# A two-layer residual RNN: input projections of 16 steps in PSUM banks of their own, recurrent matmuls at fixed addresses

**Profiler page.** One profiled execution on the slowest core, in us unless ns is written; L12 is line 12 of the kernel. 1 busy time (PEld: TensorE's weight loads), 2 busy tenths in 40 slices (PEclk: granted clock), 3 DMA queues, 4 the chain that ended last, 5 costly groups with the idle time before them and its releaser, 6 DMA issues.

```text
span 3786.1 us, 358116 instructions
## 1 busy us (share of the span) xinstructions
PE 3754.1 (99%) x148480; PEld 3741.7 (99%) x148480; DVE 2407.5 (64%) x16422; ACT 2040.3 (54%) x16401; POOL 447.0 (12%) x1550
## 2 busy tenths in 40 slices
PE   7999999999999999999999999999999999999999
PEld 7999999999999999999999999999999999999999
DVE  6666666666666666666666666666666666666665
ACT  4555555555555555555555555555555555555554
POOL 1111111111111111111111111111111111111111
PEclk9999999999999999999999999999999999999999
DMA  3000000000000000000000000000000000000000
GB/s 135 0 0 0 0 0 0 0 0 0 22 0 0 0 0 0 0 0 0 0 22 0 0 0 0 0 0 0 0 0 22 0 0 0 0 11 0 6 3 4
DMA packets 3968, 21.23 MB, mean 6 GB/s; under 512 B 472, under 2 KB 1008, under 8 KB 3312
## 3 DMA queue, kind: packets, MB, share of 16 engines
q1 hardware_dynamic: 3952, 20.99, 1.4%
HBM read 12.60 MB, written 8.39 MB: 6 GB/s over the span
## 4 chain that ended last, share of the span: by engine, by line
PE 99%; DVE 0%; issue 0%; ACT 0%; DMA 0%; POOL 0%; SPq 0%; POOLq 0%; ACTq 0%
PE Z L405 86%; PE Z L384 11%; PE Z L378 1%; ACT h_wide L266 0%; ACT h_chunk L268 0%; DVE h_wide L362 0%; DVE z_sum L354 0%; DMA w_f_x<-wx 0%; DVE w_part_h L310 0%; DVE w_part_x L310 0%; DVE b_tmp L298 0%; DVE b_part L301 0%; DVE b_rest L303 0%; ACT w_part_x L254 0%; SPq L130 0%
## 5 line engine op out<-in xcount | busy, mean ns | idle before, releaser
L405 PE MATMUL Z<-h_wide,w_part_h 128*128 128x32 f16 x131072 | 3365.5, 176 | 15.7 <-DVE h_wide L362 9.4
L405 PEld LDWEIGHTS Z<-h_wide,w_part_h 128*128 128x128 f16 x131072 | 3322.3, 96 | 17.6 <-DVE h_wide L362 10.8
L266 ACT ACTIVATE h_wide<-z_sum 128x4 f16<-128x4 f32 x8192 | 1638.5, 200 | 1739.4 <-DVE z_sum L354 1739.4
L362 DVE TENSOR_TENSOR h_wide<-h_chunk,h_wide 128x4 f16<-128x4 f32 x8192 | 1349.4, 165 | 826.0 <-ACT h_chunk L268 711.4
L354 DVE TENSOR_REDUCE z_sum<-Z 128x4 f32<-128x8 f32 x8192 | 1338.3, 163 | 545.8 <-PE Z L405 429.0
L268 ACT ACTIVATE h_chunk<-z_sum 128x4 f32<-128x4 f32 x8192 | 1553.6, 190 | 0.0
L384 PE MATMUL Z<-x_part,w_part_x 128*128 128x32 f16 x16384 | 500.0, 176 | 0.0
L208 POOL TENSOR_TENSOR x_part<-X,h_chunk 128x64 f16<-128x64 f32 x256 | 82.4, 322 | 3191.2 <-ACT h_chunk L268 3191.2
L384 PEld LDWEIGHTS Z<-x_part,w_part_x 128*128 128x128 f16 x16384 | 458.7, 96 | 0.0
L378 PE MATMUL Z<-b_select,b_part 128*128 128x32 f16 x1024 | 180.4, 176 | 13.4 <-DVE b_part L301 9.4
L186 POOL TENSOR_TENSOR x_part<-X,x_part 128x64 f16<-128x64 f16 (+1 forms) x512 | 164.9, 322 | 117.1 <-POOL x_part L191 46.6
(11 more groups left out here) (13 smaller groups left out, 4.5 us busy)
## 6 DMA issues: line engine op xcount, KB each, us to landing
X<-x_t SPq DMA_DIRECT2D x1, 8064.0 KB, 27.6
out_t<-X SPq DMA_DIRECT2D x3, 2048.0 KB, 7.5
w_f_x<-wx SPq DMA_DIRECT2D x4, 512.0 KB, 4.4
w_f_h<-wh SPq DMA_DIRECT2D x4, 512.0 KB, 5.6
out_t<-X SPq DMA_DIRECT2D x1, 1024.0 KB, 4.3
out_t<-X SPq DMA_DIRECT2D x1, 512.0 KB, 2.7
out_t<-X SPq DMA_DIRECT2D x1, 256.0 KB, 2.0
X<-x_t SPq DMA_DIRECT2D x1, 128.0 KB, 3.9
```

Of the source, the lines that this page charges most:

```text
L266: nc.scalar.activation(h_part[l][:, half(h), HI, :], z_sum[l][:, half(h), :], ACT.Tanh, scale=1.0 / WSCALE)
L362: nc.vector.tensor_tensor(h_part[l][:, half(h), LO, :], h_chunk[l][:, half(h), u, :], h_part[l][:, half(h), HI, :], ALU.subtract).then_inc ...
L405: last = nc.tensor.matmul(Z[l][h][:, at:at + NW], w_part["h", l][:, k, w, mm * P:(mm + 1) * P], h_wide[l][:, k, :], start=False, stop=True ...
```

**Timings so far.**

- time, median of 3 runs: 3789.84 us (3788.65 to 3790.41)
- the profiled execution: 3788.75 us, span 3786.1 us
- granted TensorE clock, share of full: 0.998
- TensorE matmul busy: 3754.1 us (99%), 148480 matmuls
- TensorE weight load busy: 3741.7 us (99%)
- VectorE busy: 2407.5 us (64%)
- ScalarE busy: 2040.3 us (54%)
- GpSimd busy: 447.0 us (12%)
- the chain that ended last: PE 99%; of it line 405 86%, line 384 11%, line 378 1%

**Task.**

```python
def layer(x, h0, Wx, Wh, b):                  # x (2, 2048, 512), h0 (2, 512), Wx and Wh (512, 512)
    xw = jnp.einsum('ntd,dh->nth', x, Wx) + b
    def step(prev_h, xw_t):
        next_h = jnp.tanh(prev_h @ Wh + xw_t)
        return (next_h, next_h)
    _, hs = jax.lax.scan(step, h0, jnp.swapaxes(xw, 0, 1))
    return jnp.swapaxes(hs, 0, 1)

x = x + layer(x, cond, L0_Wx, L0_Wh, L0_b)
x = x + layer(x, cond, L1_Wx, L1_Wh, L1_b)
```

**Change tried.** A chunk now has U = 16 steps, so there are 128 chunks. Each layer has three neighbouring PSUM banks: one for each half of the recurrent sums, and the middle one for the chunk's projections and bias. `project` writes the middle bank, with 64 columns in each matmul and one bias matmul of 128 columns. The matmuls of every step write the same columns of their half's bank, overwriting with the step's first one, and VectorE's sum takes the four numbers of each output (two parts in each of two banks) in one instruction. TensorE's loop over chunks holds an inner loop over 8 pairs of steps, run twice; the counts that its waits need come from both loop counters. GpSimd handles the states of a chunk in two parts, 12 steps and 4 steps.

```diff
-    U = 8
-    PAIR = 2
+    U = 16
     CW = M * U * B
-    XW = PAIR * CW
     C = x_t.shape[1] // CW
     S = 2
     HI, LO = 0, 1
...
+    V = 8
+    PARTS = (slice(0, 12), slice(12, U))
+    BANK = 512
+    GROUP = U * S * B
...
-        Z = [[ctx.enter_context(nc.psum_tensor(f"Z{l}_{h}", [P, 512], fp32)) for h in range(H)] for l in L]
-        z_chunk = [[z[:, 0:MH * U * S * B].rearrange("p (m u s b) -> p m u s b", m=MH, u=U, s=S) for z in zs]
-                   for zs in Z]
+        banks = ctx.enter_context(nc.psum_tensor("banks", [P, (H + 1) * len(L) * BANK], fp32))
+
+        def z_bank(l, h):
+            return (l * (H + 1) + H * h) * BANK
+
+        def xw_bank(l):
+            return (l * (H + 1) + 1) * BANK
+
+        def xw_at(l, m):
+            return xw_bank(l) + m * GROUP
+
+        def z_terms(l, h, u):
+
+            first, second = sorted((z_bank(l, h), xw_at(l, h * MH) + u * S * B))
+            return bass.AP(banks, first, [[(H + 1) * len(L) * BANK, P], [GROUP, MH], [1, B],
+                                         [second - first, 2], [B, S]])
...
                 return 1
-            return 2 * c + (0, 3)[l]
+            return 3 * c + (-1, 4)[l]
+
+        def used(c, part):
+
+            return (c + 1) * len(PARTS) + part + 1
...
+            def add_states(l, c, part):
+                now = PARTS[part]
+                nc.gpsimd.tensor_tensor(chunk(c)[:, :, now, :], chunk(c)[:, :, now, :], h_chunk[l][:, :, now, :],
+                                        ALU.add).then_inc(h_used[l], 1)
+
+            def split_x1(c, part):
+
+                now = PARTS[part]
+                wait_apart(tanh_done[0], c * (H * U) + H * now.stop)
+                nc.gpsimd.tensor_tensor(x_part[1][:, :, now, HI, :], chunk(c)[:, :, now, :], h_chunk[0][:, :, now, :],
+                                        ALU.add).then_inc(x_hi[1], 1)
+                add_states(0, c, part)
+                wait_apart(h_used[0], used(c, part))
+                wait_apart(x_hi[1], c * len(PARTS) + part + 1)
+                nc.gpsimd.tensor_tensor(x_part[1][:, :, now, LO, :], chunk(c)[:, :, now, :], x_part[1][:, :, now, HI, :],
+                                        ALU.subtract).then_inc(x_ready, 1)
...
+                for part, now in enumerate(PARTS):
+                    if u == now.start:
+                        act.wait_ge(h_used[l], used(c - 1, part))
...
-                        nc.vector.tensor_reduce(z_sum[l][:, half(h), :],
-                                                z_chunk[l][h][:, :, u, :, :].rearrange("p m s b -> p m b s"),
-                                                AX.X, ALU.add).then_inc(sum_ready[l], 1)
+                        nc.vector.tensor_reduce(z_sum[l][:, half(h), :], z_terms(l, h, u), AX.XY,
+                                                ALU.add).then_inc(sum_ready[l], 1)
...
-            def project(l, c):
-
-                for h in range(H):
-                    nc.tensor.matmul(z_chunk[l][h][:, :, :, HI, :], b_part[l][:, :], b_select[:, half(h), :, :],
-                                     start=True, stop=False, skip_group_check=True)
-                    for m in range(MH):
-                        mm = h * MH + m
-                        for k in range(M):
-                            for w in range(S):
-                                last = nc.tensor.matmul(
-                                    Z[l][h][:, m * U * S * B:(m + 1) * U * S * B],
-                                    w_part["x", l][:, k, w, mm * P:(mm + 1) * P],
-                                    x_part[l][:, k, :, :, :].rearrange("p u s b -> p (u s b)"),
-                                    start=False, stop=False, skip_group_check=True)
+            def project(l):
+
+                into = banks[:, xw_bank(l):xw_bank(l) + M * GROUP]
+                last = nc.tensor.matmul(into.rearrange("p (m u s b) -> p m u s b", m=M, u=U, s=S)[:, :, :, HI, :],
+                                        b_part[l][:, :], b_select[:, :, :, :],
+                                        start=True, stop=False, skip_group_check=True)
+                for m in range(M):
+                    for k in range(M):
+                        for w in range(S):
+                            last = nc.tensor.matmul(
+                                banks[:, xw_at(l, m):xw_at(l, m) + GROUP],
+                                w_part["x", l][:, k, w, m * P:(m + 1) * P],
+                                x_part[l][:, k, :, :, :].rearrange("p u s b -> p (u s b)"),
+                                start=False, stop=(m, k, w) == (M - 1, M - 1, S - 1), skip_group_check=True)
                 last.then_inc(proj_done[l], 1)
 
-            def step(l, c, u, before_second=None):
+            def step(l, t):
 
                 for hk in range(H):
                     for h in range(H):
                         if hk == 0:
 
-                            pe.wait_ge(h_ready[l], halves(c, u, h))
+                            pe.wait_ge(h_ready[l], t * H + h + 1)
                         for m in range(MH):
-                            mm = h * MH + m
-                            at = (m * U + u) * S * B
-                            if hk == H - 1 and mm == 0 and before_second:
-                                before_second()
+                            at = z_bank(l, h) + m * GROUP
                             for k in range(hk * MH, (hk + 1) * MH):
                                 for w in range(S):
                                     last = nc.tensor.matmul(
-                                        Z[l][h][:, at:at + NW], w_part["h", l][:, k, w, mm * P:(mm + 1) * P],
-                                        h_wide[l][:, k, :], start=False, stop=True, skip_group_check=True)
+                                        banks[:, at:at + NW],
+                                        w_part["h", l][:, k, w, (h * MH + m) * P:(h * MH + m + 1) * P],
+                                        h_wide[l][:, k, :], start=(hk, m, k, w) == (0, 0, 0, 0),
+                                        stop=(hk, m, k, w) == (H - 1, MH - 1, M - 1, S - 1), skip_group_check=True)
                         if hk == H - 1:
                             last.then_inc(z_ready[l], 1)
 
...
-            project(0, 0)
+            project(0)
             pe.wait_ge(wh_ready[0], M)
-            for u in range(U):
-                step(0, 0, u)
+            for t in range(U):
+                step(0, t)
             pe.wait_ge(b_step, 2 * B_STEPS)
             pe.wait_ge(wx_ready[1], M)
             pe.wait_ge(wh_ready[1], M)
-            pe.wait_ge(x_ready, x_splits(0, 1))
-            pe.wait_ge(sum_ready[0], H * U)
-
-            def turn(c, last=False):
-
-
-                project(0, c)
-                step(0, c, 0)
+
+            with nc.Fori(1, C, engines=(mybir.EngineType.PE,)) as c:
+                pe.wait_ge(x_ready, x_splits(0, c))
+                pe.wait_ge(sum_ready[0], c * (U * H))
+                project(0)
                 pe.wait_ge(x_ready, x_splits(1, c - 1))
-
-                pe.wait_ge(h_ready[1], (c - 1) * (H * U) + H)
-                project(1, c - 1)
-                step(1, c - 1, 0)
-                for u in range(1, U - 1):
-                    step(0, c, u)
-                    step(1, c - 1, u)
-                step(0, c, U - 1)
-
-                def await_next():
-
-                    pe.wait_ge(x_ready, x_splits(0, c + 1))
-                    pe.wait_ge(sum_ready[0], (c + 1) * (H * U))
-
-                step(1, c - 1, U - 1, before_second=None if last else await_next)
-
-
-            with nc.Fori(1, C - 1, engines=(mybir.EngineType.PE,)) as c:
-                turn(c)
-            turn(C - 1, last=True)
+                pe.wait_ge(sum_ready[1], (c - 1) * (U * H))
+                project(1)
+                with nc.Fori(0, U, V, engines=(mybir.EngineType.PE,)) as u:
+                    for v in range(V):
+                        step(0, c * U + u + v)
+                        step(1, (c - 1) * U + u + v)
 
             pe.wait_ge(x_ready, x_splits(1, C - 1) - 1)
-            pe.wait_ge(h_ready[1], (C - 1) * (H * U) + H)
-            project(1, C - 1)
+            pe.wait_ge(sum_ready[1], (C - 1) * (U * H))
+            project(1)
             for u in range(U):
-                step(1, C - 1, u)
```

More of the change, by code:

```diff
@@ L37, in residual_rnn_pair @@
     BPARTS = 3
-    STORES = [64, 64, 64, 32, 16, 8, 4, 2, 2]
-    assert sum(STORES) == C and all(n % PAIR == 0 for n in STORES)
+    STORES = [32, 32, 32, 16, 8, 4, 2, 1, 1]
+    assert sum(STORES) == C
     B_STEPS = 3 * BPARTS - 1
     W_BLOCKS = [(kind, k) for kind in ("x", "h") for k in range(M)]
-    assert len(W_BLOCKS) <= U and BPARTS < U
+    assert len(W_BLOCKS) + BPARTS < U
     wx, wh, bias = (wx0, wx1), (wh0, wh1), (b0, b1)
@@ L118, in x_splits @@
                 return 1
-            return 2 * c + (0, 3)[l]
+            return 3 * c + (-1, 4)[l]
+        def used(c, part):
```

(90 more changed lines are left out.)

**Predicted.** TensorE was taken to bound the whole changed stretch: 127 turns of 27.9 us (matmuls plus three loop edges) are 3543 us, with 72 us for the ends about 3612 us; predicted 3610 us, range 3570 to 3690 us.

**After the run.** Run time went down by 2.9%.

The kernel takes 3678.28 us (3676.21 to 3678.68), against 3789.24 us for the kernel before in the same runs: a ratio of 0.9707, with a 95% interval of 0.969 to 0.9724. That is 111 us, or 2.9%. The forecast was 3610 us, with a range of 3570 to 3690 us.

The account below looks back on a forecast made before the run.

Parts of the forecast that it names:

- The price of a wide matmul: TensorE's projection and bias matmuls: 30 ns for 64 columns, 55 ns for 128, estimated near the lower bound.
- The edges of the loops: TensorE's loops: an edge costs some 0.08 us; three edges add 0.24 us to a new turn of 16 pairs.
- The longer sum: VectorE's sum (163 ns) reads 16 numbers in place of 8: 10 to 20 ns more, about what the slack takes.
- The slower outcome: Sum across banks and TensorE's waits lengthen each pair by 0.13 us: 264 us, about 3870 us; chance of slower 0.06.
- The ends: Time outside the loop's turns: 46 us before, growing to 72 us as 16 more steps run alone at 1.61 us each.

**Why the prediction was right in its direction and mechanism, and where its sum was off.**

**The main cause.** TensorE was busy 99% of the time before, at one matmul each 25.0 ns, so the time follows the number of matmuls; 16 pairs of steps (a pair is one step of each layer) now need 1090 in place of 1160, and a projection matmul of 64 columns costs 29.3 ns. With the projections put back to 32 columns, and the banks, the fixed addresses, the wide bias matmuls and the inner loop kept, the kernel took 3846.09 us, against 3678.28 with 64 columns and 3789.24 before. The wide projections are thus worth 168 us, and the rest of the change costs 57 us, with the loops' edges and a stop in mid-turn, told below, as its largest parts. The difference is the 111 us gained.

**The price of a wide matmul: right, but not derived.** The prediction took 30 ns for 64 columns, between bounds of 25 and 50 ns, and 55 ns for 128. The trace shows 29.3 and 61 ns, and the two projections of a turn take 2.00 us in the mean where 2.03 were forecast. The place between the bounds was an estimate that no row of the kernel before showed, and the direction hung on it: at 50 ns, the price of two matmuls of 32 columns, the kernel would have come out at about the 3846 us measured with 32 columns, slower than before.

**The edges of the loops: mis-sized.** An edge is the extra time where one pass of a loop ends and the next begins. The prediction took 0.08 us for it, what was left of a turn of before, 14.68 us, when 584 matmuls were taken off as 14.6 us. The turn has 580 (512 recurrent, 64 projection, 4 bias), and at 25.05 ns these are 14.53 us, so an edge was worth some 0.15 us. Three edges at 0.08 us made 0.24; the outer edge measured 0.396 us and the inner one 0.136, together 0.53. The 0.29 us left out, times 127 turns, are 37 us of the miss, and three edges at 0.15 would have left 10 us of it. The waits that the change put at the turn's top explain little of the outer edge: with them back inside the last step its distance of starts fell only from 421 to 372 ns in the mean, and the kernel took 3692.81 us. The trace shows what else changed: the taken branch started 0.22 us ahead of the turn's last matmul in the kernel before, 0.08 us ahead after the change, and not ahead at all with the waits moved.

**The stop in mid-turn: left out of the sum.** GpSimd now adds layer 0's states after 12 of 16 steps, while TensorE runs steps that wait for VectorE, where the kernel before did that work while TensorE ran projections. VectorE's subtraction, 164 ns otherwise, takes 365 ns while GpSimd's addition of 384 ns runs, and 216 ns pass between the starts of two matmuls in place of 25. That is 0.20 us a turn, 26 us in 127 turns. With this addition left out the stop was gone. The kernel, at 3665.25 us, got back only 13 of the 26 us: other steps then lost 0.06 us a turn at their starts, and the second projection started 0.03 us later.

**The longer sum: right in kind, a little too generous.** VectorE's sum now reads 16 numbers in two PSUM banks in place of 8 in one. The prediction expected 10 to 20 ns more for it, about as much as the steps had to spare. It is 8 ns (171 against 163), and not all of it was free: with the sum reading the 8 numbers of one bank the kernel took 3666.93 us, 11 us less.

**The slower outcome.** The prediction's way to a slower kernel was that the sum across banks and waits whose counts come from two loop counters lengthen each pair of steps by 0.13 us. The 1024 recurrent matmuls of a turn took 25.95 us from first start to last; 16 pairs at 1.60 us are 25.6, so a pair got 0.02 us longer in the mean, the stop and the inner edge included.

**The sum again.** A turn measured 28.40 us in the mean, and the forecast's terms give 27.92. The difference is +0.29 us for the edges, +0.20 for the stop, -0.03 for the projections and +0.01 for the steps. The ends, 71.9 us, came out as forecast (72). The forecast's own addition was 3 us low: 127 turns, 3543 us, and 72 us of ends are 3615 us, not 3612.

**What to carry to other kernels.**

Where TensorE runs short matmuls one after the other, count them: 8192 fewer, with twice the columns in the rest, gave 168 us here. Count exactly, as the small terms (a loop's edge) are what is left when a large count is taken from a measured turn; four matmuls too many, 0.10 us, hid most of an edge of 0.15 us. Before work of GpSimd is moved to another time, look at what VectorE does there: an addition that was free beside projections cost a stop of 216 ns in each turn once it ran between pairs of steps.

**What the runs showed of the hardware that was not expected.**

- A loop body twice as long is not merely slow to arrive. Without the inner loop the jump back stopped TensorE for 4.78 us in the turn shown, the granted clock was 0.50 in the 3.4 us behind it (the lower of its two levels, 1.2 and 2.4 GHz), and the kernel took 5182.55 us; the queue of instructions carried 22.99 MB in place of 0.21.
- A stop can be half free. Taking away 0.20 us in each turn brought 0.09: gaps at the starts of other steps grew by 0.06 us in sum and other waits by 0.05. That these steps had lived on the slack which the stop gave fits, but was not tested.
- Moving register instructions and waits from behind a branch to ahead of it shortened the outer edge by only 0.05 us in the mean and lengthened the inner loop's from 142 to 228 ns: the next matmul came 0.11 us sooner behind the branch, but the branch itself, 0.08 us ahead of the last matmul until then, came 0.01 us behind it.
